# Attention on one core: the product with v three slots behind the scores, two landing buffers, held-back casts

### What does this kernel compute?

```python
def _L0_attn_ref(x, w_q, w_kv, w_dense):   # 16 heads, 4 groups, 128 columns a head
    q = jnp.einsum('bsh,he->bse', x, w_q).reshape(b, sq, GROUPS, HPG, KVC)
    kv = jnp.einsum('bsh,he->bse', x, w_kv)
    k, v = jnp.split(kv, 2, axis=-1)
    ...
    scores = jnp.einsum('bqgpd,bkgd->bgqpk', q, k) * (SCALE / LAYER_INDEX)
    ...
    scores = jnp.where(causal[None, None, :, None, :], scores, -jnp.inf)
    probs = jax.nn.softmax(scores, axis=-1).astype(x.dtype)
    ctx = jnp.einsum('bgqpk,bkgd->bqgpd', probs, v).reshape(b, sq, HEADS * KVC)
    return jnp.einsum('bse,eh->bsh', ctx, w_dense)
...
x = x + 0.5 * _L0_ffn_ref(_layernorm(x, axis=-1), ...)
x = x + _L0_attn_ref(_layernorm(x, axis=-1), ...)
x = x + 0.5 * _L0_ffn_ref(_layernorm(x, axis=-1), ...)
```

### What was edited?

`attend` and the dense product of a head now come three slots after its scores; there is one more slot at the end. `turned` has two buffers, used in turn, and a transpose waits for the casts of the head two before. GpSimd casts the head two slots back instead of one, and before that waits until VectorE has split all the probabilities of the head after it. `probsT` has 13 instead of 15 blocks of 128 columns, with the same order of blocks and one expression for all four casts.

```diff
--- before.py
+++ after.py
@@ -955,7 +955,8 @@
 HL = 2
 K_COLS = GROUPS * D
 PT_STEP = 3 * P
-PT_COLS = 15 * P
+PT_COLS = 13 * P
+LAST_LAG = 3
 PROB_SCALE = 2.0 ** 15
 PROB_AT = (0, P, 3 * P, 6 * P)
 PROB_COLS = 10 * P
@@ -1045,8 +1046,8 @@
         for b in range(B):
             for h in range(HEADS):
                 slot(b, h)
-        slot(B, 0)
-        slot(B, 1)
+        for h in range(LAST_LAG):
+            slot(B, h)
     return run
 
 
@@ -1096,7 +1097,7 @@
         expo = sb("exponentials", [P, PROB_COLS])
         p_factor = sb("prob_factor", [P, 2, QT])
         prob = sb("probs", [P, HL * PROB_COLS], F16)
-        turned = sb("turned", [P, HL * PROB_COLS], F16)
+        turned = sb("turned", [P, 2, HL * PROB_COLS], F16)
         pT = sb("probsT", [P, HL, PT_COLS], F32R)
         cT = sb("ctxT", [P, 2, HL, SEQ], F32R)
 
@@ -1141,10 +1142,10 @@
 
             return prob_halves(i).rearrange("p (j h k) -> p j h k", h=HL, k=P)[:, :, half]
 
-        def landed(i):
+        def landed(n, i):
 
             at = HL * PROB_AT[i]
-            return turned[:, at:at + HL * (i + 1) * P]
+            return turned[:, n % 2, at:at + HL * (i + 1) * P]
 
         def pair_of(i):
 
@@ -1157,9 +1158,8 @@
 
         def cast(i):
 
-            if i == 0:
-                return pT[:, :, 0:P].rearrange("p h (j q) -> p j h q", q=P)
-            return pT[:, :, i * P:i * P + (i + 1) * PT_STEP].rearrange("p h (j q) -> p j h q", q=PT_STEP)[:, :, :, 0:P]
+            blocks = pT[:].rearrange("p h (b q) -> p b h q", q=P)
+            return blocks[:, i:i + 3 * i + 1:3]
 
         def scores_bank(i):
 
@@ -1177,8 +1177,8 @@
             for n in range(B * HEADS):
                 for pair in (1, 0):
                     sp.wait_ge(p_lo, done_of(n, 2 * pair))
-                    reach(sp, t_cast, done_of(n - 1, 2 * pair))
-                    sp.dma_start_transpose(pair_columns(turned, pair).rearrange("p (j q) -> p j q", q=P),
+                    reach(sp, t_cast, done_of(n - 2, 2 * pair))
+                    sp.dma_start_transpose(pair_columns(turned[:, n % 2], pair).rearrange("p (j q) -> p j q", q=P),
                                            pair_columns(prob, pair)).then_inc(t_landed[pair], 16)
             if out is not None:
                 out_rows = out.rearrange("b (t p) c -> b p t c", p=P)
@@ -1264,15 +1264,15 @@
                     mm.then_inc(d_ready, 1)
 
             def slot(b, h):
-                now, prev2 = unit(b, h, 0), unit(b, h, 2)
+                now, last = unit(b, h, 0), unit(b, h, LAST_LAG)
 
                 def place(p):
                     what = projections(h).get(p)
                     if what and has_projection(b, h, what):
                         project(b + 1 if h >= 14 and what in NEXT_ITEM else b, use_index(b, h, p), what)
 
-                if prev2:
-                    attend(prev2)
+                if last:
+                    attend(last)
                 if now:
                     scores(now, 3)
                     scores(now, 2)
@@ -1281,11 +1281,11 @@
                     scores(now, 1)
                     scores(now, 0)
                 place("C")
-                if prev2:
-                    dense(prev2, 0)
+                if last:
+                    dense(last, 0)
                 place("D")
-                if prev2:
-                    dense(prev2, 1)
+                if last:
+                    dense(last, 1)
                 place("E")
                 place("F")
 
@@ -1358,7 +1358,7 @@
                     dve.tensor_tensor(x, x, dn[half][:], ALU.add).then_inc(x_added, 1)
 
             def slot(b, h):
-                now, prev, prev2 = unit(b, h, 0), unit(b, h, 1), unit(b, h, 2)
+                now, prev, last = unit(b, h, 0), unit(b, h, 1), unit(b, h, LAST_LAG)
 
                 def place(p):
                     what = projections(h).get(p)
@@ -1371,8 +1371,8 @@
                         split_probs(prev, i)
                 if now:
                     score_max(now, 3)
-                if prev2:
-                    split_context(prev2)
+                if last:
+                    split_context(last)
                 if now:
                     score_max(now, 2)
                     score_max(now, 1)
@@ -1390,7 +1390,7 @@
                     if 9 <= h < 13:
                         layer_norm_apply(b + 1, h - 9)
                 place("F")
-                if h == 1 and prev2:
+                if h == LAST_LAG - 1 and last:
                     add_to_x(b - 1)
 
             for t in range(QT):
@@ -1478,13 +1478,15 @@
                 pool.wait_ge(t_landed[pair_of(i)], 16 * (n + 1))
 
                 reach(pool, c_ready, n)
-                pool.tensor_copy(cast(i), landed(i).rearrange("p (j h q) -> p j h q", h=HL, q=P)).then_inc(t_cast, 1)
+                pool.tensor_copy(cast(i), landed(n, i).rearrange("p (j h q) -> p j h q", h=HL, q=P)).then_inc(t_cast, 1)
 
             def slot(b, h):
-                prev = unit(b, h, 1)
-                if prev:
+                u = unit(b, h, 2)
+                if u:
+                    if u[2] + 1 < B * HEADS:
+                        pool.wait_ge(p_lo, done_of(u[2] + 1, 0))
                     for i in reversed(range(QT)):
-                        cast_turned(prev, i)
+                        cast_turned(u, i)
                 if 8 <= h < 12 and not (isinstance(b, int) and b >= B - 1):
                     ln_rstd(b + 1, h - 8)
```

### What did one profiled run look like?

How to read it: one execution, slowest core, us unless ns; L and a number is a source line. 1 busy time by engine, 2 the same in 40 slices (tenths; PEclk the granted TensorE clock), 3 DMA queues, 4 the chain that set the end, 5 groups by cost and what they waited for, 6 DMA issues and landing times. The chain is left out here.

```text
span 2883.3 us, 47189 instructions
## 1 busy us (share of the span) xinstructions
PE 2690.5 (93%) x15460; PEld 2431.5 (84%) x15460; DVE 2195.1 (76%) x5550; ACT 947.9 (33%) x2560; POOL 896.0 (31%) x1944
## 2 busy tenths in 40 slices
PE   6999999999967898989999999899799999999998
PEld 5999999999955787878787878787699999999997
DVE  5888888888866776767777777776688888888887
ACT  3111111111115665666666666666311111110110
POOL 4332333233212333233333333333323333323331
PEclk8999999999988999999999999999799999999999
DMA  5000000000012333333333333333400000000000
GB/s 176 1 1 1 1 1 1 1 1 1 1 63 57 74 74 74 74 74 74 74 74 74 74 74 75 73 74 78 126 15 8 1 8 9 8 1 9 8 8 8
DMA packets 378739, 117.37 MB, mean 41 GB/s; under 512 B 338560, under 2 KB 377472, under 8 KB 378496
## 3 DMA queue, kind: packets, MB, share of 16 engines
q1 hardware_dynamic: 378496, 114.36, 17.2%
HBM read 26.24 MB, written 4.19 MB: 11 GB/s over the span
## 5 line engine op out<-in xcount | busy, mean ns | idle before, releaser
L444 PE MATMUL ffn_ring<-ffn_mix_weights,ffn_yT 128*128 128x384 f32 x6144 | 1251.1, 345 | 16.2 <-DVE ffn_mix_weights L672 8.4
L444 PEld LDWEIGHTS ffn_ring<-ffn_mix_weights,ffn_yT 128*128 128x128 f32 x6144 | 1088.5, 191 | 61.0 <-issue 8.6
L611 DVE SCALAR_TENSOR_TENSOR ffn_mix_sums<-ffn_ring,ffn_w,ffn_mix_sums 128x384 f32<-128x384 f32 x896 | 550.9, 616 | 247.4 <-PE ffn_ring L444 228.4
L1481 POOL CAST attn_probsT<-attn_turned 128x1024 fp32r<-128x1024 f16 (+3 forms) x512 | 354.4, 734 | 739.0 <-DMA attn_turned<-attn_probs 727.9
L495 PE MATMUL ffn_ring<-ffn_out_weights,ffn_avT 128*128 128x512 f32 x1536 | 441.0, 398 | 3.1 <-POOL ffn_avT L903 3.1
L1327 DVE TENSOR_REDUCE attn_score_neg_max<-attn_scores 128x1 f32<-128x512 f32 (+3 forms) x512 | 248.4, 488 | 173.6 <-PE attn_scores L1231 164.8
L1196 PE MATMUL attn_ctx<-attn_probsT,attn_v 128*128 128x256 f32 (+2 forms) x1536 | 294.4, 344 | 84.5 <-POOL attn_probsT L1481 83.8
L1196 PEld LDWEIGHTS attn_ctx<-attn_probsT,attn_v 128*128 128x128 f32 x1536 | 255.5, 200 | 120.7 <-POOL attn_probsT L1481 100.3
L1196 PE MATMUL attn_scores<-attn_kT,attn_qT 128*128 128x256 f32 (+2 forms) x1536 | 330.0, 343 | 12.5 <-ACT attn_exponentials L1417 11.0
L1417 ACT ACTIVATE attn_exponentials<-attn_scores,attn_score_neg_max 128x512 f32<-128x512 f32 (+3 forms) x512 | 268.8, 528 | 170.4 <-DVE attn_score_neg_max L1327 167.7
L495 PEld LDWEIGHTS ffn_ring<-ffn_out_weights,ffn_avT 128*128 128x128 f32 x1536 | 283.2, 189 | 29.2 <-POOL ffn_avT L903 4.6
(11 more groups left out here) (134 smaller groups left out, 2764.2 us busy)
## 6 DMA issues: line engine op xcount, KB each, us to landing
ffn_mix_stage<-in_L_ffn_q_proj_dram SPq DMA_DIRECT2D x32, 128.0 KB, 2.6
ffn_mix_stage<-in_L_ffn_k_proj_dram SPq DMA_DIRECT2D x32, 128.0 KB, 2.6
ffn_mix_stage<-in_L_ffn_v_proj_dram SPq DMA_DIRECT2D x32, 128.0 KB, 2.9
ffn_out_stage<-in_L_ffn_o_proj_dram SPq DMA_DIRECT2D x16, 256.0 KB, 3.3
attn_turned<-attn_probs SPq DMA_TRANSPOSE x256, 3.4
out_dram<-x SPq DMA_DIRECT2D x8, 512.0 KB, 3.0
x<-in_L_attn_x_dram SPq DMA_DIRECT2D x7, 512.0 KB, 7.7
attn_weight_stage<-in_L_attn_w_q_dram SPq DMA_DIRECT2D x4, 512.0 KB, 8.5
```

Source lines behind the costliest of these rows:

```text
L444: last = pe.matmul(bank[:, 0:QKV], yT[:, t % 2, h, k * P:(k + 1) * P], wm[:, e, wh, k], start=(n == 0), stop=(n == 3 * CK - 1))
L611: dve.scalar_tensor_tensor(into, bank[:, 0:QKV], w[:, t, e:e + 1], into, ALU.mult, ALU.add).then_inc(mix_done, 1)
L1481: pool.tensor_copy(cast(i), landed(i).rearrange("p (j h q) -> p j h q", h=HL, q=P)).then_inc(t_cast, 1)
```

### How fast was the old version?

| what | value |
|---|---|
| time, median of 3 | 2873.9 us |
| the profiled execution's own time | 2885.1 us |
| its span | 2883.3 us |
| mean granted clock of TensorE | 0.972 |
| TensorE matmuls busy | 2690.5 us (93%) |
| VectorE busy | 2195.1 us (76%) |
| ScalarE busy | 947.9 us (33%) |
| GpSimd busy | 896.0 us (31%) |
| GpSimd's casts into `probsT`, 512 | 354.4 us busy |
| the transposing DMAs, 256 | 3.4 us each from issue to landing |

### What was predicted before the run?

TensorE was taken to set the pace in the attention stage. Waits 73 plus slow matmuls 10, minus 16, 10 and 2 given back, made 55 us saved: 2819 us, between 2795 and 2850.

### What happened to the run time?

The kernel now needs 3.7% less time.

The changed kernel took 2765.68 us (median of four runs, 2763.0 to 2767.78) against 2873.49 us for the kernel before, timed with it. The ratio is 0.9627, with a 95% interval of 0.9615 to 0.9639: 108 us less. The profiled execution took 2764.28 us, with a span of 2762.5 us. That of the kernel before took 2885.1 us, 12 us more than its median, so the two traces differ by 121 us.

What follows compares the result with a forecast made beforehand.

Steps and rivals of the forecast that it cites:

- the main mechanism: Attention stage: giving the casts a whole slot more ends nearly all of TensorE's 73 us of waits before the product with v.
- The waits for casts: TensorE's idling before the product with v in attention, 53 times, 73 us in all, said to go nearly entirely.
- The slow matmuls behind a wait: TensorE's products and scores run longer after idling in attention; an estimated 10 us would go with the waits.
- 26 us were to be given back: Attention: a 7.7 us loop on ScalarE and VectorE keeps 16 us in light slots; other waits for exponentials take 10 us.
- The extra slot at the end: One drain slot is the only added matmul, copy or DMA work; 2 us in the sum, a few us at most.
- The way to the other side: GpSimd's casts beside maxima and context split stretch the loop to 9 us, giving about 2910 us; chance of slower 0.07.
- The second landing buffer: Doubling the landing buffer in attention means transposes need not wait for the newest casts; no size of its own.

### Why was the prediction right in direction and too small?

The kernel became 108 us faster, 2765.7 us, where 2819 us was forecast, between 2795 and 2850. The direction and the main mechanism were right; three terms of the sum were mis-sized, and one part of the change was never priced.

**The main cause.** The extra slot of lag takes the chain of split, transpose and cast off TensorE. In the profiled executions its wait for the casts fell from 83.8 us to none, and it was busy for 40 us less in the attention stage with the same matmuls: some 27 us because its clock no longer dropped to half, and the rest because matmuls behind a wait start late. Other waits gave back some 8 us (scores from 11.0 to 17.9, dense product from 2.8 to 4.2). That is 83.8 + 40.3 - 8.3 = 116 us, the length by which the stage shrank. But the lag has this effect only together with the other two parts. With the lag alone the kernel took 2921 us, slower than before by 47 us. With lag and two buffers but casts not held back it took 2914 us; with lag and hold but one landing buffer, 2876 us; with the two buffers alone, 2870 us. Of the combinations tried, only all three give 2766 us; the hold without the lag was not tried.

**The waits for casts were put at 73 us.** That was read from 905 to 1985 us, and the stage is longer at both ends. Over all of it, from 885 to 2043 us, they were 83.8 us: 3.3 us more ahead of that stretch and 7.7 us more behind it.

**The slow matmuls behind a wait were put at 10 us.** This was the largest miss: the trace has 40 us. The 10 us were an estimate from one wait of 3.04 us, behind which a product took 3.89 instead of 2.10 us, and no count of such waits was made. The granted clock stayed at 0.50 for almost 6 us after the work resumed, a loss of 2.9 us. Nor was that wait typical: behind another wait of 3.04 us the clock stayed at 1.00 and the product took 2.20 us. Over the stage the clock was at half in 14 stretches, 58 us in all, eleven of them 3.4 us long. TensorE worked in 53 of the 58 us, a loss of 27 us. The other 13 us go mostly with the start of a group behind a wait, which cannot begin while the group ahead of it runs out: behind a wait of 1.62 us at full clock, that and a later start of the scores came to 0.29 us, and some 0.3 us for each of 60 waits for casts would be 17 us, less what the added waits for scores cost.

That the half clock goes with the wait was shown by keeping TensorE at work: with 32 us of useless matmuls put into the long waits, three of the 14 stretches were left, and the kernel was 11 us faster (22 us in the profiled executions). In an unprofiled execution the half clock costs less than in the profiled one of before. The mean granted clock of a whole execution gives an estimate: what it lacks of 1, times the execution's length, is about 80 us for the profiled one of before (0.972 of 2883 us) and 69 us for the median one (0.976), and about 45 and 47 us for the changed kernel (0.984 and 0.983). So by this estimate some 22 of the 108 us are the clock's, and the 11 us by which the profiled execution of before lost more are about the 12 us by which it was longer than the median. The page "TensorE: Matmul & The Clock Gate" of the Trainium skill, section "HAM oscillation — how this bites in real kernels", tells of the same pattern, a wait for data that lets the engine throttle so that the next tile starts cold. This trace agrees on the pattern, with 0.50 behind 14 waits, the shortest of them 1.78 us.

**26 us were to be given back, since the loop of maxima, exponentials and splits was said to take 7.7 us.** It gave back 7 us. In the changed kernel light slots follow each other every 7.15 or 7.16 us with no wait on TensorE at all, so the loop takes no longer than that. The 156 us that ScalarE waited for the maxima were no sign of a limit: they are still 163 us in the faster kernel. They are in the loop, but the loop had slack. The extra slot at the end had been put at 2 us more; from the last scores to the last dense product the kernel took 16.5 us before and 16.8 us after.

**The way to the other side was real, but not where it was looked for.** The prediction feared that casts would slow the maxima and the context split. They did not: the maxima read PSUM alone, and the context split has one of its two tensor inputs there. The maximum over 512 columns and the context split ran beside a cast in 13 and 14 of 128 slots before the change and in 126 and 127 after it, and took 688 and 680 ns before, 683 and 679 ns after. What suffers is the split of the probabilities, whose two tensor inputs lie in SBUF. With the casts let loose beside it, the split of 256 columns took 1066 instead of 477 ns and that of 128 columns 768 instead of 344; the engines took turns, each operation ending soon after the one it had met. All splits took 412 instead of 248 us, the scores waited 128 instead of 18 us for exponentials, and the kernel took 149 us longer. The hold, one wait of GpSimd on VectorE, is what prevents this, and the prediction gave it no term. It is needed because of the lag: `probsT` has one buffer, so the casts wait for the product with v of the head before, and with the longer lag that product ends while VectorE is splitting (GpSimd waited 604 us for it without the hold, and 11 us before the change). Letting only the last split meet a cast cost 63 us, so the cost grows with the overlap.

This is what the page "SBUF — State Buffer" of the Trainium skill states in "SBUF: two separate sides": VectorE with two SBUF inputs and a GpSimd operation that reads SBUF contend for one pair of ports, and "the other fully blocks". By that rule the splits and casts exclude each other and the PSUM readers go free, and these traces agree on both.

**The second landing buffer** was described rightly as freeing the transposes from the newest casts, but it was not said that the hold makes it necessary. The hold puts a head's casts behind the next head's splits; with one buffer the next transposes wait for these casts, ScalarE waits 145 us for the transposes before it may overwrite what they read, and the gain is gone. Before the change the same buffer, with the smaller `probsT`, was worth 5 us.

### What carries over to other kernels?

Before a stage is pipelined deeper, ask which engines its freed work will run beside: an extra slot of slack can move another engine's work into the busiest part of the loop, and a wait that pins it to a harmless place can be worth more than the slack. In this kernel, VectorE's operations with two SBUF inputs were best kept apart from GpSimd's casts, and the operations that read PSUM put beside them. And price TensorE's waits not by their idle time alone: here 84 us of waits brought 40 us more of busy time. Read how much of that is half clock from the granted clock over the whole stage, not from one wait, since a wait of 3.04 us was followed by half clock once and by full clock once.

### What did the runs show of the hardware?

- A GpSimd cast and a VectorE split with two SBUF inputs hold each other up for nearly whole operations: a split of 128 columns took 344 ns alone and 1072 ns on average in the run in which 118 of 128 met a cast under way, and that cast, which itself had met the split before, took 1223 instead of 1041 ns. VectorE's operations on PSUM beside the same casts kept their durations within 1%.
- Some small operations on SBUF suffer too, others do not. In the trace of the kernel before, the scaling of two columns (the probability factor) took 170 ns on average where no cast ran (117 of them) and 384 ns in the midst of casts (132 of them); the layer norm's product of 256 columns took 414 and 801 ns (15 and 11). In the same trace the reciprocal of two columns (156 and 154 ns) and the layer norm's statistics of 256 columns (418 and 416 ns) did not change.
- TensorE's granted clock fell to half 2.1 us after its last matmul in one wait of 3.04 us, and full clock came back 5.8 us after the work had resumed; behind another wait of 3.04 us it stayed full. With casts held back only in part, two of seven waits of 1.68 us were followed by half clock.
